# Attention stage of a two-layer graph kernel: reciprocal deviations on ScalarE, another order on TensorE, other load times

## What was changed

In the attention stage the reciprocal deviations of both layer norms are computed by ScalarE as exp(-0.5 ln(v + eps)), in four small activations for each step; the power on GpSimd and both variance instructions on VectorE go, and the lag of five steps (`LATE`) between variance and use is dropped. On TensorE `source` (now lag 1) and `scores` (now lag 3) stand ahead of `outputs` at the end of the step, and `gates` comes first. On VectorE `score` stands ahead of the two mixing operations; on ScalarE `gate_exp` comes ahead of `parts_over`. Outside the steps: eight lookups of places at the end of the node stage, and three at the end of the scan stage, are moved into the attention stage; `s_rows` uses the buffer of the attention stage's target rows, and is no longer zeroed; `a_edge` is set up at the start of the kernel; the first loads of source rows, edges and masks are issued during the scan stage, and three of the first four loads of target rows after its end.

```diff
+        AHEAD = CH + 5
...
+                g.memset(edge[:], 0.0).then_inc(edge_set, 1)
+                pool.wait_ge(edge_set, 1)
+                g.memset(edge[:, :, :, R:R + 1], 1.0).then_inc(edge_set, 1)
...
-                for k in range(EARLY):
-                    find(k, last_node)
...
-            rows = SS("s_rows", [P, U, G, D])
...
-                g.memset(rows[:], 0.0).then_inc(zeroed, 1)
-                g.memset(edge[:], 0.0).then_inc(edge_set, 1)
-                pool.wait_ge(edge_set, 1)
-                g.memset(edge[:, :, :, R:R + 1], 1.0).then_inc(edge_set, 1)
...
-                    if c == 0:
-                        pool.wait_ge(zeroed, 1)
...
-                    find(EARLY + c, last_node)
+                    find(c, last_node)
...
-                for k in range(EARLY + CH, AHEAD):
+                for k in range(CH, AHEAD):
...
+                    if isinstance(c, int) and U <= c < 2 * U:
+                        load_source(sp, c - U, slot)
+                        load_edge(sp, c - U, slot)
+                        load_mask_rows(sp, c - U, slot)
...
-                for c in range(U):
-                    load_source(sp, c, c)
-                sp.wait_ge(edge_set, 2)
-                for c in range(U):
-                    load_edge(sp, c, c)
-                    load_mask_rows(sp, c, c)
...
-                for c in range(U):
-                    load_target(sp, c, c)
+                load_target(sp, 0, 0)
...
+                        if c > 0:
+                            load_target(sp, c, slot)
...
-                def rstds(c, slot, turn):
-                    h = slot % 2
-                    sem_wait(pool, var1_ready, c)
-                    sem_wait(pool, var2_ready, c, back=LATE)
-                    sem_wait(pool, rstdm_ready, c, back=2)
-                    sem_wait(pool, xs_ready, c, back=2)
-                    sem_wait(pool, out_ready, c, back=LATE + 2)
-                    g.tensor_tensor(rstd[:, h, :], var[:, h, :], power[:], ALU.pow).then_inc(rstd_ready, 1)
-                def rstds_end(c, slot, turn):
-                    if not isinstance(c, int) or c + LATE < CH:
-                        return
-                    h = 1 - slot % 2
-                    sem_wait(pool, var2_ready, c)
-                    sem_wait(pool, out_ready, c, back=2)
-                    g.tensor_tensor(rstd[:, h, 2 * G:3 * G], var[:, h, 2 * G:3 * G], power[:, 0:G], ALU.pow).then_inc(rstd_ready, 1)
...
-                unrolled(CH, (move, 0), (write_a, 7), (rstds, 1), (rstds_end, 1 + LATE), (write_b, 7), (find_rest, 0))
+                unrolled(CH, (move, 0), (write_a, 7), (write_b, 7), (find_rest, 0))
...
-                pipeline(pe, CH, (source, 2), (scores, 4), (gates, 5), (target, 2), (values, 4), (queries, 3), (keys, 3),
-                         (skips, 3), (edges, 1), (outputs, 5))
+                pipeline(pe, CH, (gates, 5), (target, 2), (values, 4), (queries, 3), (keys, 3),
+                         (skips, 3), (edges, 1), (source, 1), (scores, 3), (outputs, 5))
...
+                def log_var_1(c, slot, turn):
+                    sem_wait(act, mv_ready, c)
+                    sem_wait(act, rstd1_ready, c, back=1)
+                    a.activation(lvar1[:], mv[:, slot % 2, :, 1], ACT.Ln, bias=eps[:]).then_inc(lvar1_ready, 1)
+                def rstd_1(c, slot, turn):
+                    sem_wait(act, lvar1_ready, c)
+                    sem_wait(act, rstdm_ready, c, back=2)
+                    sem_wait(act, xs_ready, c, back=2)
+                    a.activation(rstd1[:, slot % 2, :], lvar1[:], ACT.Exp, scale=-0.5).then_inc(rstd1_ready, 1)
+                def log_var_2(c, slot, turn):
+                    sem_wait(act, ssq_ready, c, k=G)
+                    sem_wait(act, rstd2_ready, c, back=1)
+                    a.activation(lvar2[:], ssq[:, slot % 2, :], ACT.Ln, bias=eps[:], scale=1.0 / D).then_inc(lvar2_ready, 1)
+                def rstd_2(c, slot, turn):
+                    sem_wait(act, lvar2_ready, c)
+                    sem_wait(act, out_ready, c, back=2)
+                    a.activation(rstd2[:, slot % 2, :], lvar2[:], ACT.Exp, scale=-0.5).then_inc(rstd2_ready, 1)
...
-                    sem_wait(act, rstd_ready, c, back=-LATE)
+                    sem_wait(act, rstd2_ready, c)
...
-                                            scale=rstd[:, 1 - slot % 2, 2 * G + j:2 * G + j + 1])
+                                            scale=rstd2[:, slot % 2, j:j + 1])
...
-                def variance_2(c, slot, turn):
-                    h = slot % 2
-                    sem_wait(dve, ssq_ready, c, k=G)
-                    sem_wait(dve, rstd_ready, c, back=2 - LATE)
-                    v.tensor_scalar(var[:, 1 - h, 2 * G:3 * G], ssq[:, h, :], 1.0 / D, EPS, ALU.mult, ALU.add).then_inc(var2_ready, 1)
...
-                def variance_1(c, slot, turn):
-                    h = slot % 2
-                    sem_wait(dve, mv_ready, c)
-                    sem_wait(dve, rstd_ready, c, back=2)
-                    v.tensor_scalar(var[:, h, 0:2 * G], mv[:, h, :, 1], EPS, None, ALU.add).then_inc(var1_ready, 1)
...
-                         (aggregate, 1), (variance_1, 1), (variance_2, 6), (spread_target, 2), (weigh, 4), (scales, 1),
-                         (scan, 4), (scan_weight, 4), (mix_difference, 5), (mix_both, 5), (messages, 4),
-                         (differences, 4), (score, 3))
+                         (aggregate, 1), (spread_target, 2), (weigh, 4), (scales, 1),
+                         (scan, 4), (scan_weight, 4), (score, 3), (mix_difference, 5), (mix_both, 5), (messages, 4),
+                         (differences, 4))
```

More of the change, by code:

```diff
@@ L175, in gnn_kernel @@
         place_of = S("places_found", [P, T], I32)
-        EARLY = 8
-        AHEAD = EARLY + CH + 8
+        AHEAD = CH + 5
         chunk_rows_sb = S("chunk_rows", [P, 2, U, G, D])
@@ L214, in gnn_kernel @@
             pe_step, dve_step, pool_step, ld = (sem(n) for n in ("setup_pe", "setup_dve", "setup_pool", "setup_loads"))
-            pads, fill_set = sem("pads_set"), sem("fill_set")
+            pads, fill_set, edge_set = sem("pads_set"), sem("fill_set"), sem("edge_set")
             n_loads = [0]
@@ L935, in sems @@
                 return [sm(f"{name}{i}") for i in range(k)]
-            rows = SS("s_rows", [P, U, G, D])
+            rows = chunk_rows_sb[:, 1]
             total = SS("s_total", [P, U, G, D])
@@ L947, in gnn_kernel @@
             fetched, s_mask_in, stored = sems("s_rows_in"), sems("s_mask_in"), sems("s_stored")
-            edge_set = sm("s_edge_set")
-            (exps_ready, zeroed, weighted, turned_in, scanned, back_ready, den_ready, rec_ready, ratio_ready,
-             total_ready) = (sm("s_" + n) for n in ("exps", "zeroed", "weighted", "turned", "scanned", "back",
+            (exps_ready, weighted, turned_in, scanned, back_ready, den_ready, rec_ready, ratio_ready,
+             total_ready) = (sm("s_" + n) for n in ("exps", "weighted", "turned", "scanned", "back",
              "den", "rec", "ratio", "total"))
@@ L1106, in gnn_kernel @@
             mv = SS("a_mean_var", [P, 2, 2 * G, 2])
-            var = SS("a_var", [P, 2, 3 * G])
-            rstd = SS("a_rstd", [P, 2, 3 * G])
+            lvar1 = SS("a_log_var1", [P, 2 * G])
+            lvar2 = SS("a_log_var2", [P, G])
+            rstd1 = SS("a_rstd1", [P, 2, 2 * G])
+            rstd2 = SS("a_rstd2", [P, 2, G])
+            eps = SS("a_eps", [P, 1])
             rstdm = SS("a_rstd_masked", [P, 2, G])
             shift = SS("a_shift", [P, 2, G])
-            power = SS("a_power", [P, 3 * G])
             xn = SS("a_normal", [P, 2, 2, G, D])
@@ L1138, in gnn_kernel @@
             moved, written = sems("a_moved"), sems("a_written")
-            (prepared, bn_done, mv_ready, var1_ready, rstd_ready, rstdm_ready, shift_ready, xs_ready,
+            (prepared, bn_done, mv_ready, lvar1_ready, rstd1_ready, lvar2_ready, rstd2_ready, rstdm_ready, shift_ready, xs_ready,
              xd_ready, sT_psum, sT_ready, dT_psum, dT_ready, eaT_psum, eaT_ready, k_psum, q_psum, q_ready, x_psum,
@@ L1142, in gnn_kernel @@
              run_done, runw_done, lden_ready, rec_ready, msg_ready, diff_ready, z_psum, ez_ready, lez_ready,
-             beta_ready, part_ready, mix_ready, y_psum, ssq_ready, var2_ready, out_ready) = (sm("a_" + n) for n in
-            ("prepared", "bn_done", "mv", "var1", "rstd", "rstdm", "shift", "xs", "xd", "sT_psum", "sT",
+             beta_ready, part_ready, mix_ready, y_psum, ssq_ready, out_ready) = (sm("a_" + n) for n in
+            ("prepared", "bn_done", "mv", "lvar1", "rstd1", "lvar2", "rstd2", "rstdm", "shift", "xs", "xd", "sT_psum", "sT",
              "dT_psum", "dT", "eaT_psum", "eaT", "k_psum", "q_psum", "q", "x_psum", "x", "prod", "alpha_psum", "carried",
              "top", "gap", "over", "exp", "v_psum", "wv", "run_done", "runw_done", "lden", "rec", "msg", "diff",
```

(49 more changed lines are left out.)

## What the kernel has to compute

```python
x = _layernorm(x + _L0_gnn_ref(x, edge_index, edge_attr_2, ...))
x = _layernorm(x + _L1_gnn_ref(x, edge_attr_64, edge_index, ...))
# in _L1_gnn_ref
kj = k[src] + e                                    # e: projected edge features
alpha = jnp.einsum('ehc,ehc->eh', q[dst], kj) * scale
expa = jnp.exp(alpha - segment_max(alpha)[dst])
alpha = expa / (segment_sum(expa)[dst] + 1e-16)
out = segment_sum((v[src] + e) * alpha[..., None])
x_r = m @ Wskip.T + bskip
beta = sigmoid(concat([out, x_r, out - x_r]) @ Wbeta.T)
out = beta * x_r + (1.0 - beta) * out
return out @ W_m2n.T
# in _layernorm: (x - m) / jnp.sqrt(v + 1e-5)
```

## The kernel as it stood

| | before |
|---|---|
| device time, median of 3 runs | 2423.95 us (2421.99 to 2426.95) |
| the profiled execution: its own time, its span | 2432.11 us, 2429.4 us |
| busy over the span: PE, DVE, ACT, POOL | 87%, 89%, 74%, 79% |
| attention stage, 1600 to 2200 us: one step (34 executions of most lines) | 17.6 us |
| attention stage, same stretch: the power on GpSimd (L1214) | 2309 ns, once a step |
| attention stage, same stretch: the two variance instructions on DVE (L1508, L1466) | 193 and 172 ns, each once a step |
| attention stage, same stretch: ACT's waits for `source` on PE (L1333) | 94.8 us |
| end of the scan stage: spacing of place lookups on GpSimd | 1.3 us (1.00 busy, 0.30 issue) |
| last power of the run (L1223, 4 values) | 1.04 us |

### Its profile

The page is one execution under the profiler, slowest core; times in us unless marked ns, Lnnn a source line. Parts: engine busy times, 40 slices in busy tenths (PEclk is TensorE's granted clock), DMA queues, the critical chain, the costliest instruction groups (busy, mean ns, idle before and its releaser), DMA issues.

```text
span 2429.4 us, 45412 instructions
## 1 busy us (share of the span) xinstructions
PE 2117.4 (87%) x9364; PEld 1406.9 (58%) x9364; DVE 2152.4 (89%) x6432; ACT 1796.4 (74%) x5199; POOL 1925.2 (79%) x1852
## 2 busy tenths in 40 slices
PE   2999999999999999994888782799999999999995
PEld 1677777777777777673565551455555555555553
DVE  3899999999999999994999994788898988989883
ACT  0899998999999999996555551477777777777774
POOL 1889989889998988997777775778877777777754
PEclk9999999999999999997655755799999999999997
DMA  1677777777777777763555554233333333333311
GB/s 62 191 250 246 241 236 247 250 242 250 237 243 246 249 244 246 238 238 117 160 166 166 167 167 161 92 117 108 119 114 105 128 104 129 104 125 108 104 41 38
DMA packets 185952, 412.81 MB, mean 170 GB/s; under 512 B 67077, under 2 KB 90648, under 8 KB 185884
## 3 DMA queue, kind: packets, MB, share of 16 engines
q1 hardware_dynamic: 135060, 335.15, 40.8%
q0 software_dynamic: 50176, 76.79, 11.6%
q10 hardware_dynamic: 648, 0.15, 0.0%
HBM read 258.09 MB, written 180.12 MB: 180 GB/s over the span
## 4 chain that ended last, share of the span: by engine, by line
DVE 24%; PE 16%; issue 7%; POOL 3%; DVEq 1%; ACT 1%; SPq 0%; DMA 0%; POOLq 0%; ACTq 0%
DVE s_running L1020 5%; DVE a_stats L1482 4%; PE banks L1315 4%; PE banks L1071 4%; DVE a_running_weight L1530 2%; DVE s_running_exp L1022 2%; DVE a_target_T L1459 2%; DVE a_top L1442 2%; PE banks L1317 2%; PE banks L1073 2%; PE banks L1262 2%; PE banks L1248 2%; DVE a_mix_T L1543 1%; POOL chunk_rows L457 1%; DVE a_beta_difference L1537 1%
## 5 line engine op out<-in xcount | busy, mean ns | idle before, releaser
L890 ACT ACTIVATE node_squares<-node_x 128x256 bf16<-128x256 f32 x784 | 317.5, 407 | 84.4 <-DVE node_x L646 84.1
L810 PE MATMUL banks<-w_out,node_xrT 128*128 128x257 f32 x1568 | 371.8, 380 | 0.1
L810 PEld LDWEIGHTS banks<-w_out,node_xrT 128*128 128x128 f32 x1568 | 297.8, 190 | 125.0 <-issue 93.6
L646 DVE SCALAR_TENSOR_TENSOR node_x<-banks,node_beta,chunk_rows 128x256 f32<-128x256 f32 x784 | 338.8, 477 | 11.1 <-ACT node_beta L875 7.3
L731 POOL TENSOR_TENSOR node_rstd<-node_var,node_power 128x8 f32<-128x8 f32 x196 | 329.6, 1682 | 18.0 <-DVE m_index L664 5.3
L1055 ACT ACTIVATE s_weighted<-msgs,s_exp 128x64 f32 (+1 forms) x784 | 192.4, 333 | 146.3 <-DVE s_exp L1009 146.3
L609 DVE BATCH_NORM_STATS2 node_stats<-chunk_rows 128x6 f32<-128x256 f32 x784 | 273.4, 410 | 6.9 <-DMA chunk_rows<-in_x 6.9
L457 POOL DMA_INDIRECT places_found<-place,srcr_i x196 | 231.5, 1181 | 58.9 <-issue 57.7
L461 POOL DMA_INDIRECT out<-a_out,first_i x196 | 211.8, 1081 | 64.7 <-issue 53.3
L794 PE MATMUL banks<-ident,chunk_rows 128*128 128x128 f32 x1568 | 214.8, 280 | 55.1 <-DVE chunk_rows L633 55.0
L457 POOL DMA_INDIRECT m_rows<-in_x,m_index x196 | 212.2, 1083 | 50.5 <-issue 24.7
(11 more groups left out here) (226 smaller groups left out, 5294.1 us busy)
## 6 DMA issues: line engine op xcount, KB each, us to landing
chunk_rows<-in_x SPq DMA_DIRECT2D x196, 512.0 KB
out<-node_out SPq DMA_DIRECT2D x195, 512.0 KB, 2.7
src_rows<-m_rows SPq DMA_DIRECT2D x49, 512.0 KB, 4.2
touched<-s_total SPq DMA_DIRECT2D x49, 512.0 KB, 3.0
chunk_rows<-src_rows SPq DMA_DIRECT2D x49, 512.0 KB, 3.5
chunk_rows<-touched SPq DMA_DIRECT2D x49, 512.0 KB, 4.6
s_mask<-mask_rows SPq DMA_DIRECT2D x49, 128.0 KB, 4.4
a_mask<-mask_rows SPq DMA_DIRECT2D x49, 128.0 KB
```

The costliest lines, as they stand in the source:

```text
L646: last = v.scalar_tensor_tensor(x2[:, slot, j, :], banks[:, 4 + j, 0:D], beta[:, slot, j:j + 1], x1[:, slot, j, :], ALU.mult, ALU.add)
L810: last = t.matmul(banks[:, 4 + j, 0:D + 1], xrT[:, slot % 2, j * P:(j + 1) * P], w_out[:], start=True, stop=True)
L890: a.activation(sq[:, slot, j, :], x2[:, slot, j, :], ACT.Square, accum_out=ssq[:, slot, j:j + 1]).then_inc(ssq_ready, 1)
```

## Forecast, written ahead of the run

The prediction took TensorE to bound an attention step of about 16.7 us. It summed 45 us from the steps, about 9 and some 5 at the boundaries and about 3 in the drain to 62 us off: 2364 us, range 2340 to 2400.

## Timing with the edit

Faster: a run takes 4.3% less time than it did.

The changed kernel takes 2322.53 us (median of 4 runs, 2320.63 to 2326.07), against 2425.45 us of the kernel before in the same comparison: a ratio of 0.957, 95% interval 0.955 to 0.960, so 103 us less. The prediction had 2364 us and a range of 2340 to 2400.

The account below looks back on a forecast made before the run.

Parts of the forecast that it names:

- which engines wait for each other: Attention stage: TensorE waits 39.3 us for the mix; VectorE waits 31.2 us for scores and 20.0 us for reciprocals.
- TensorE would be the bound: Attention step: with source and scores ahead of outputs, TensorE works while VectorE mixes and bounds a step of about 16.7 us.
- the size of the step: Attention stage: a step of about 16.7 us, 0.95 us less in 48 steps, 45 us in all.
- the floor of 16.4 us for TensorE: Attention step: TensorE's 278.2 us busy of 300 taken as about 16.4 us of a step.
- The 0.3 us that the prediction allowed for waits beyond the floor: Attention step: about 16.7 us expected, against TensorE's busy time of about 16.4 us.
- the power as a link in a chain: Attention step: the power, 2.3 us of GpSimd, leaves ScalarE's chain; ScalarE had waited 29.7 us for it.
- the four activations: Attention step: four small activations on ScalarE at 0.2 us each, giving about 13.9 us, still under TensorE.
- The way to a slower kernel: Activations delay source, holding up scores and outputs: an 18.2 us step costs 27 us, ending near 2434 us; slower had 0.04.
- the boundary into the scan stage: Into the scan stage GpSimd came last, with eight lookups of 1.3 us; without them about 9 us go.
- The zeroing of the old rows: At the scan stage's start: the memset of 3.5 us behind the lookups isn't what the scans wait for.
- the boundary into the attention stage: As attention fills, the 2.3 us power stands behind four gathers on GpSimd; that and early loads give some 5 us.
- the drain: End of the attention stage: with powers of 1 us in its chain, about 3 us less.

## Looking back

### Why the prediction was wrong

**The main cause** is the attention step, 17.40 us before and 15.80 after in the mean of all 48, 77 of the 105 us between the two profiled spans. Two limits stood close together there, and each half of the change takes one away. One was the alternation of TensorE and VectorE: TensorE waited for the mix ahead of the outputs, VectorE for the scores behind them. The other was GpSimd, which was 97% full with its issue time, although its busy share was 80%. Four kernels show it by the step:

| attention step | power on GpSimd, variances on VectorE | deviations on ScalarE |
|---|---|---|
| old orders | 17.40 us | 16.78 us |
| new orders | 16.66 us | 15.80 us |

The kernels on the right have the rest of the change too, so eleven lookups more in the attention stage and the early loads; the load times don't touch the step, which is 15.80 us with the first loads put back as well. Without the shorter first and last steps the four are 17.66, 17.02, 16.85 and 15.97 us, with the same picture. Neither half gives the whole; the orders give 0.74 us alone and 0.98 beside the other half, the deviations 0.62 and 0.86. With both, TensorE is busy in 300.0 of 300 us and bounds the step; VectorE, with 287.1, is close behind.

**Right: which engines wait for each other, and that TensorE would be the bound.** The prediction said that source and scores ahead of outputs would give TensorE work while VectorE mixes. With everything of the change but the new orders, a kernel of 2374.4 us, TensorE waited 9.2 us in 300 for the mix (19.9 in the kernel before); with source moved ahead and ScalarE's new order as well, 2336.8 us, it was 1.4 us.

**Wrong: the size of the step.** The prediction had 17.65 us going to 16.7, thus 45 us in all, and it was 77 us. The start was right, 17.66 us over the 32 steps in the middle of the stage; the end was 15.97. The step that failed is the floor of 16.4 us for TensorE, which took 278.2 us busy in 300 as work. Over the same 32 steps TensorE was busy 16.36 us a step before and 15.97 after, with as many matmuls (1984 and 1985), and with the old orders put back into the changed kernel 16.37 again. So busy time isn't work where the engine stops once a step. At the stop the modelled end of the last matmul counts as busy, 0.16 us, and behind it the second group came 0.54 us after the first in place of 0.43: 0.27 of the 0.39 us; the rest was not traced. The pace of matmuls in a row gives 15.96 us, and that could be read from the trace before (two projections, L1274 and L1275, started 0.86 us apart). The Trainium skill, page Perfetto Trace Analysis, section Identifying the Most-Contended Engine, says that matmul busy time "is not a good measure of how close you are to roofline" and names instead the rate of the products against the peak (MFU) and the share of weight loads. The trace agrees as to the weight loads: they went from 156.0 to 174.0 us in 300, up 11.6%, close to the rate of the steps (17.66 / 15.97, 10.6% up), matmul busy time only 7.8%. The 0.3 us that the prediction allowed for waits beyond the floor did not appear.

**Wrong by omission: GpSimd.** The prediction counted the power as a link in a chain, 2.3 us long, not as load. Before the change GpSimd had 239.4 us busy and 52.7 us of issue in 300, 97% of the time; with the new orders and the power left in place, 99.5%, and the step stopped at 16.66 us. With the power left there the orders brought less than half of what the step won, 0.74 of 1.60 us, and that kernel took 2392.6 us. Moving the deviations is nearly as large a part of the gain as the orders.

**Nearly right: the four activations.** They were put at 0.2 us each; they took 0.29, 0.28, 0.20 and 0.20 us, and ScalarE was not the bound (251.8 us busy in 300). The way to a slower kernel, ScalarE holding up the source on TensorE, did not occur: TensorE shows no wait at 1700 to 2000 us. Two slips in the prediction's sums change nothing: 13.0 us and four times 0.2 are 13.8, not 13.9, and 62 us off 2424 are 2362, not 2364.

**Right: the boundary into the scan stage.** About 9 us were predicted for the eight lookups, 9.8 were measured. This part was not run alone. But the two kernels that have the eight lookups there (the one before, and the one with only the new orders) reach the first running sum of the scan stage at 1149.8 and 1148.6 us, and the four without them at 1139.5 to 1140.7. The zeroing of the old rows was not what the scans waited for, as predicted: from the stage's first copy to its first sum it took 7.0 us with and without it.

**Wrong: the boundary into the attention stage.** 5 us were predicted for the power and the early loads together, without a share for either; it was 18.7. The power and the gathers ahead of it are more than all of the 5: from first statistics to first shift it took 9.8 and 9.9 us in the two kernels with the power on GpSimd, and 4.1 to 4.2 in the four without, so 5.6 us less. The loads were mis-sized still more: between the last store and the first target load the queue issued nineteen others, one after the other. That stretch was 12.2 us before and 2.6 us after. Three of the four target loads that the change moved behind the barrier stood ahead of it. With the first loads alone put back the kernel took 2336.6 us, and 10.8 us more from last sum to first gather. Another 2.9 us of this stretch are the same loads issued faster in that run than in the kernel before (2.05 against 3.71 us for the four target loads, for one; 3.00 in the kernel with only the new orders); why is open.

**Wrong: the drain.** 3 us less were predicted, and it got 1.0 longer. From the last running sum to the end of the last scatter's issue on GpSimd it went from 29.5 to 28.9 us, so a sum of 0.6 us was all that the missing powers gave there; from that to the end of the span it took 9.4 us in place of 7.8. That last wait is 7.8 us in both kernels with the power on GpSimd and 9.3 to 9.4 in the four with the deviations on ScalarE, so neither the orders nor the load times make it; what does is open.

**Open:** how much of the 0.62 us of the deviations alone is the work that VectorE lost (two variances, 0.37 us by their rows) and how much the power, since no run took one without the other. The orders of VectorE and ScalarE were not run apart either, nor was each of the things moved between stages.

### What to carry to other kernels

The floor of an engine is its instructions at the pace that they keep in an unbroken row, not its busy time; in this kernel, with one stop a step, the two differed by 0.39 us a step (16.36 busy, 15.97 in the unbroken row). Take a step's length and its busy time from the same whole steps: the mean over a stage holds first and last steps, which were shorter here (17.40 us against 17.66). Before calling an engine slack, add its issue time to its busy time: with the new orders and the power left on it, GpSimd at 81.5% busy was full, since nearly each indirect transfer had 0.3 us of issue ahead of it. When two limits of nearly the same length bind a step, undo each half of the change by itself; the gains of the halves did not add up to that of both (0.74 + 0.62 against 1.60 us).

### What the hardware showed that was not expected

- Many indirect transfers on GpSimd started 1.30 us apart, 1.00 busy and 0.30 of issue; some were busy longer, up to 1.9 us. The 0.30 us stood ahead of nearly every one, and it isn't in the busy share of the page: with the new orders and the power left on GpSimd, 244.5 us busy and 54.0 of issue left no room in 300.
- A single queue of DMA issues is a serial engine too: nineteen issues between the last store and the first target load, most of them 0.3 to 0.7 us each, took 11 to 12 us in the three kernels that have them there. With them issued earlier, and three target loads later, the first gather came 10.8 us sooner.
